# Message-passing GNN on one core: the last two node blocks of each step one behind the other, and block ends without a GpSimd drain

**Profiler page.** How to read it: one execution, slowest core, us unless ns; L and a number is a source line. 1 busy time by engine, 2 the same in 40 slices (tenths; PEclk the granted TensorE clock), 3 DMA queues, 4 the chain that set the end, 5 groups by cost and what they waited for, 6 DMA issues and landing times. The chain is left out here.

```text
span 2282.1 us, 45694 instructions
## 1 busy us (share of the span) xinstructions
PE 1835.2 (80%) x11074; PEld 1377.0 (60%) x11109; DVE 1168.6 (51%) x3577; ACT 766.0 (34%) x1493; POOL 1408.2 (62%) x1448
## 2 busy tenths in 40 slices
PE   3666689999868888877887888787887888888987
PEld 2443434444446666766765776666775676776775
DVE  8999976443333444444444444444444344444443
ACT  7888844444331222222221222222222111111111
POOL 1333344343057777777766777777775777777775
PEclk8998899999967888889877889889887887778776
DMA  4000044452054544545444444455443444444443
GB/s 89 0 0 0 0 100 117 116 119 53 1 144 125 133 132 127 138 131 137 131 118 107 124 137 137 132 133 136 131 130 102 129 126 128 122 123 128 119 126 95
DMA packets 244899, 243.77 MB, mean 107 GB/s; under 512 B 80027, under 2 KB 211386, under 8 KB 244834
## 3 DMA queue, kind: packets, MB, share of 16 engines
q1 hardware_dynamic: 204514, 160.32, 25.9%
q0 software_dynamic: 40320, 82.66, 14.5%
HBM read 203.78 MB, written 39.03 MB: 106 GB/s over the span
## 5 line engine op out<-in xcount | busy, mean ns | idle before, releaser
L1782 POOL DMA_INDIRECT shared<-src_table,idx x1224 | 1163.7, 951 | 399.3 <-issue 347.2
L1866 ACT ACTIVATE shared<-bank,b_col 128x512 f32<-128x512 f32 x312 | 214.2, 687 | 848.8 <-PE bank L1980 847.3
L1980 PE MATMUL bank<-ident,shared 128*128 128x128 f32 x1248 | 282.8, 318 | 212.2 <-DMA shared<-src_table,idx 209.7
L1989 PE MATMUL bank<-w,shared 128*128 128x128 f32 x2496 | 421.0, 323 | 2.6 <-ACT shared L1866 2.6
L1980 PEld LDWEIGHTS bank<-ident,shared 128*128 128x128 f32 x1248 | 189.0, 159 | 357.3 <-DMA shared<-src_table,idx 280.3
L1999 PEld LDWEIGHTS bank<-shared 128*128 128x128 f32 x2496 | 384.7, 234 | 30.4 <-issue 16.9
L1999 PE MATMUL bank<-shared 128*128 128x39 f32 x2496 | 379.8, 311 | 20.3 <-DVE shared L1619 17.4
L1989 PEld LDWEIGHTS bank<-w,shared 128*128 128x128 f32 x2496 | 381.9, 233 | 3.7 <-issue 3.7
L1619 DVE TENSOR_TENSOR shared<-bank,b_neg 128x512 f32<-128x512 f32 x312 | 215.3, 690 | 227.3 <-PE bank L1989 225.5
L1557 DVE COPY idx<-src_sb 128x4 int32 (+1 forms) x312 | 62.6, 201 | 385.9 <-PE bank L1980 372.2
L1969 PE MATMUL bank<-shared,w1c_pair 96*128 96x512 bf16 x624 | 218.9, 437 | 14.5 <-DMA shared<-edge_table 14.5
(11 more groups left out here) (239 smaller groups left out, 2083.0 us busy)
## 6 DMA issues: line engine op xcount, KB each, us to landing
shared<-edge_table SPq DMA_DIRECT2D x316, 192.0 KB
shared<-dst_short SPq DMA_DIRECT2D x316, 117.0 KB
shared<-src_table,idx POOLq DMA_INDIRECT x1224
edge_table<-x_nm SPq DMA_DIRECT2D x104, 128.0 KB, 2.4
shared<-dst_table SPq DMA_DIRECT2D x312, 29.2 KB
x_nm<-in_edge_q SPq DMA_DIRECT2D x13, 512.0 KB, 3.7
edge_table<-x_nm SPq DMA_DIRECT2D x104, 64.0 KB, 1.9
dst_table<-shared SPq DMA_DIRECT2D x47, 96.0 KB
```

Source lines behind the costliest of these rows:

```text
L1782: pool.indirect_dma_start(out=rows[:, j, :], out_offset=None, in_=frm, in_offset=bass.IndirectOffsetOnAxis(ap=by[:, j:j + 1].bitcast(U32), ...
L1866: act.activation(r1[:, k % 2, :], z[k % 2][:, :], ACT.Relu, bias=b1_col[:, 0:1]).then_inc(relu1_done, 1)
L1980: ins = pe.matmul(z[k % 2][:, t * P:(t + 1) * P], rows[:, k * TPC + t, :], ident[:, :], start=False, stop=(t == TPC - 1), is_transpose=True)
L1989: ins = pe.matmul(y[k % 2][:, t * P:(t + 1) * P], r1[:, k % 2, t * P:(t + 1) * P], w2[:, :], start=True, stop=True)
```

**Old kernel.**

| | before |
|---|---|
| median of 3 runs | 2276.72 us (2275.12 to 2289.49) |
| profiled execution | 2283.67 us, span 2282.1 us |
| TensorE matmuls busy | 1835.2 us, 80% |
| VectorE busy | 1168.6 us, 51% |
| ScalarE busy | 766.0 us, 34% |
| GpSimd busy | 1408.2 us, 62% |

**Reference program.**

```python
for _ in range(3):
    m_in = concatenate([h[src], h[dst], edge_attr], axis=-1)
    m = relu(relu(m_in @ msg_w1 + b1) @ msg_w2 + b2) @ msg_w3 + b3
    agg = segment_sum(m, dst, num_segments=n)
    u_in = concatenate([h, agg], axis=-1)
    upd = relu(relu(u_in @ upd_w1 + c1) @ upd_w2 + c2) @ upd_w3 + c3
    h = layernorm(h + upd) * ln_g + ln_b
x = x + h
```

**Modification.** Every phase now opens its block with `no_gpsimd_drain=True`. The last two blocks become TAIL and LAST, and each stage of the step's end is called for TAIL and then for LAST, with 128 columns each. LAST has its own half of the buffers in SBUF (`own`) and lies in PSUM banks 0 and 1, where TAIL uses 6 and 7. The waits that protect a reused buffer (`later`) are left out for LAST (`again`). The `own_part` matmul of TAIL moves from before the last `summed` to after it, and LAST's stands behind TAIL's `sums_part`. At the step's end ScalarE copies the feature columns (`keep_columns`) after `parts_of`. The stores are issued for each block by itself.

```diff
         def phase(name, gather=False):
-            with nc.Block(name) as block:
+            with nc.Block(name, no_gpsimd_drain=True) as block:
                 yield block
...
             z = [bank[0], bank[1]]
             y = [bank[2], bank[3]]
             acc = [bank[4], bank[5]]
-            hid1_sum, hid2_sum, products = bank[6][:, 0:2 * P], bank[6][:, 2 * P:4 * P], bank[6]
-            change, turned_rows = bank[7][:, 0:2 * P], bank[7][:, 2 * P:4 * P]
-
-            def nodes_of(n):
-                return (TAIL, 2) if isinstance(n, int) and n == TAIL else (n, 1)
+
+            LAST = BLOCKS - 1
             def part(buffer, n):
-                b, nb = nodes_of(n)
-                return buffer[:, bass.ds(b * P, nb * P)]
-
-            def width(n):
-                return nodes_of(n)[1] * P
+                return buffer[:, bass.ds(n * P, P)]
+
+            def half(n):
+
+                return 1 if isinstance(n, int) and n == LAST else 0
+
+            def own(n):
+                return slice(half(n) * P, (half(n) + 1) * P)
+
+            def sums1(n):
+                return bank[0 if half(n) else 6][:, 0:P]
+
+            def sums2(n):
+                return bank[0 if half(n) else 6][:, 2 * P:3 * P]
+
+            def both_of(n):
+                return bank[0 if half(n) else 6][:, 0:2 * P]
+
+            def change_of(n):
+                return bank[1 if half(n) else 7][:, 0:P]
+
+            def turned_of(n):
+                return bank[1 if half(n) else 7][:, 2 * P:3 * P]
...
+            def again(n):
+
+                return later(n) and not half(n)
...
                         def hidden_of(n):
                             dve.wait_ge(product1_done, n + 1)
-                            if later(n):
+                            if again(n):
                                 dve.wait_ge(relued, n)
-                            dve.scalar_tensor_tensor(out=hid1[:, 0:width(n)], in0=part(deg, n), scalar=b3u1b_col[:, 0:1],
-                                                     in1=hid1_sum[:, 0:width(n)], op0=ALU.mult, op1=ALU.add).then_inc(hidden1_done, 1)
+                            dve.scalar_tensor_tensor(out=hid1[:, own(n)], in0=part(deg, n), scalar=b3u1b_col[:, 0:1],
+                                                     in1=sums1(n), op0=ALU.mult, op1=ALU.add).then_inc(hidden1_done, 1)
...
                         def sums_of(n):
-                            nb = nodes_of(n)[1]
                             dve.wait_ge(product3_done, n + 1)
                             if s == 0:
                                 dve.wait_ge(based, n + 1)
-                            if later(n):
+                            if again(n):
                                 dve.wait_ge(normalised, n)
-                            dve.tensor_tensor(summed_h[:, 0:width(n)], base[:, 0:width(n)] if s == 0 else part(rows_old, n),
-                                              change[:, 0:width(n)], ALU.add).then_inc(updated, 1)
+                            dve.tensor_tensor(summed_h[:, own(n)], base[:, own(n)] if s == 0 else part(rows_old, n),
+                                              change_of(n), ALU.add).then_inc(updated, 1)
                             dve.wait_ge(updated, n + 1)
-                            if later(n):
+                            if again(n):
                                 dve.wait_ge(rooted, n)
                             dve.sem_inc(stats_begun, 1)
...
                         def normalise(n):
-                            nb = nodes_of(n)[1]
+                            t = half(n)
                             dve.wait_ge(rooted, n + 1)
-                            dve.reciprocal(rstd2[:, 0:nb], rstd2[:, 0:nb]).then_inc(inverted, 1)
+                            dve.reciprocal(rstd2[:, t:t + 1], rstd2[:, t:t + 1]).then_inc(inverted, 1)
                             dve.wait_ge(inverted, n + 1)
-                            if later(n):
+                            if again(n):
                                 dve.wait_ge(kept, n)
                                 if not last_step:
                                     dve.wait_ge(turned, n)
-                            for t in range(nb):
-                                ins = dve.tensor_scalar(norm[:, t * P:(t + 1) * P], summed_h[:, t * P:(t + 1) * P], mv2[:, t, 0:1],
-                                                        rstd2[:, t:t + 1], ALU.subtract, ALU.mult)
-                            ins.then_inc(normalised, 1)
+                            dve.tensor_scalar(norm[:, own(n)], summed_h[:, own(n)], mv2[:, t, 0:1], rstd2[:, t:t + 1],
+                                              ALU.subtract, ALU.mult).then_inc(normalised, 1)
...
                         def parts_of(n):
-                            nb = nodes_of(n)[1]
+                            t = half(n)
                             dve.wait_ge(first_parts, n + 1)
-                            left = dst_left[:, 0:nb, :]
-                            now = products[:, 0:2 * width(n)].rearrange("p (b v f) -> p b v f", v=2, f=P)[:, :, 1, :]
-                            if later(n):
+                            left = dst_left[:, t, :]
+                            now = both_of(n)[:, P:2 * P]
+                            if again(n):
                                 dve.wait_ge(third_parts, n)
-                            dve.tensor_tensor(left, now, dst_rows3[:, 0:nb, 0, :], ALU.subtract).then_inc(left_ready, 1)
+                            dve.tensor_tensor(left, now, dst_rows3[:, t, 0, :], ALU.subtract).then_inc(left_ready, 1)
                             dve.wait_ge(left_ready, n + 1)
-                            dve.tensor_copy(dst_rows3[:, 0:nb, 1, :], left).then_inc(second_parts, 1)
+                            dve.tensor_copy(dst_rows3[:, t, 1, :], left).then_inc(second_parts, 1)
                             dve.wait_ge(second_parts, n + 1)
-                            dve.tensor_tensor(dst_rows3[:, 0:nb, 2, :], left, dst_rows3[:, 0:nb, 1, :],
+                            dve.tensor_tensor(dst_rows3[:, t, 2, :], left, dst_rows3[:, t, 1, :],
                                               ALU.subtract).then_inc(third_parts, 1)
...
+                        for stage in [hidden_of, sums_of, normalise, keep] + [parts_of] * (not last_step):
+                            stage(TAIL)
+                            stage(LAST)
                         if not last_step:
-                            parts_of(TAIL)
                             tail_parts_of()
                     @block.gpsimd
...
                         def store(n):
-                            b, nb = nodes_of(n)
+                            t = half(n)
                             if last_step:
                                 sp.wait_ge(kept, n + 1)
-                                sp.dma_start(out[bass.ds(b * P, P), :], out_rows[:, 0, :]).then_inc(stored, 16)
-                                if nb == 2:
+                                if t:
                                     sp.dma_start(out[FULL * P:N, :], out_rows[0:REST, 1, :]).then_inc(stored, 16)
+                                else:
+                                    sp.dma_start(out[bass.ds(n * P, P), :], out_rows[:, 0, :]).then_inc(stored, 16)
                                 return
                             sp.wait_ge(src_rows_out, n + 1)
-                            if nb == 1:
-                                sp.dma_start(early_table[bass.ds(b * P + (1 + new * LOW), P), :], src_rows[:, 0, :]).then_inc(early_stored, 16)
-                            sp.dma_start(src_new[bass.ds(b * P, nb * P), :].rearrange("(b p) f -> p b f", p=P),
-                                         src_rows[:, 0:nb, :]).then_inc(stored, 16)
+                            if not isinstance(n, int) or n < TAIL:
+                                sp.dma_start(early_table[bass.ds(n * P + (1 + new * LOW), P), :], src_rows[:, 0, :]).then_inc(early_stored, 16)
+                            sp.dma_start(src_new[bass.ds(n * P, P), :], src_rows[:, t, :]).then_inc(stored, 16)
                             sp.wait_ge(third_parts, n + 1)
-                            sp.dma_start(dst_new[bass.ds(b * P, nb * P), :].rearrange("(b p) f -> p b f", p=P),
-                                         dst_rows3[:, 0:nb, :, :].rearrange("p b s f -> p b (s f)")).then_inc(stored, 16)
+                            sp.dma_start(dst_new[bass.ds(n * P, P), :],
+                                         dst_rows3[:, t, :, :].rearrange("p s f -> p (s f)")).then_inc(stored, 16)
...
                         def columns(n):
                             act.wait_ge(turned, n + 1)
-                            if later(n):
+                            if again(n):
                                 act.wait_ge(products_ready, n)
-                            act.activation(turned_now[:, 0:width(n)], turned_rows[:, 0:width(n)], ACT.Identity,
+                            act.activation(turned_now[:, own(n)], turned_of(n), ACT.Identity,
```

(115 more changed lines are left out.)

25 lines of the change are left out of this document (9 added, 16 removed).

**Estimate beforehand.** The edge loop carries nearly all the time; at step ends the dependent TensorE, VectorE and ScalarE chain sets the next start. Gains 4.0 + 0 + 1.2 = 5.2 us, from 2276.7 to 2271.5 us, range 2264 to 2279.

**Outcome.** Run time stayed within half a per cent, down by 0.24%.

The changed kernel takes 2273.89 us as a median of 20 runs (2269.88 to 2278.70); the kernel before, in 20 runs beside it, takes 2279.53 us (2274.09 to 2289.49). The ratio is 0.9976, with a 95% interval of 0.9966 to 0.9985: 5.5 us less (2279.53 x 0.0024), between 3.4 and 7.8 us. Forecast were 5.2 us less.

What follows compares the result with a forecast made beforehand.

Steps and rivals of the forecast that it cites:

- three terms: First two step ends 4.0 us in all, last step's end 0, block ends without the drain 1.2 us; sum 5.2 us.
- First two ends: At each of the first two step ends, overlapping the last two blocks saves 2.0 us, 4.0 in all.
- 3.1 us of savings: Per step end: update matmuls 0.6 us, products about 1.0, other three TensorE stages, ScalarE and VectorE some 1.5.
- 1.1 for queueing: Per step end, 1.1 us taken back for VectorE's statistics and normalise queue and the last block's later u1a product.
- 1.03 us for one block's products: Step-end products matmuls cost 2.07 us for the pair of blocks, 1.03 each; a loop block took 0.68.
- The last end: In the last step, VectorE's three additions and multiplications, run twice with their fixed cost, eat the lead: 0 gain.
- The drain: At phase ends, GpSimd being idle long before, dropping the drain saves 0.2 us per phase, six phases, 1.2 us.
- The feared other side: Last-block waits or doubled semaphore hops cost 1 us at each of three ends, drain worth nothing: 2280 us.

**Why the prediction was right in its sum, and which terms of it were not.**

The change made the kernel faster by 5.5 us (ratio 0.9976, 0.9966 to 0.9985); 5.2 us were forecast, with 2271.5 us against the measured 2273.89. The time forecast started from a median of 3 runs, 2276.72 us, where 20 runs gave 2279.53. The sum held, but none of its three terms did, and that they met is in part luck: the gain of the two blocks was forecast too small, and against it stand a gain of the drain that was not there in this form and a wait for GpSimd that had not been thought of.

**The main cause: the last two blocks overlap at the step ends.** After the last window addition nothing is left but a chain from TensorE to VectorE to ScalarE and back for 256 nodes, and cut into two blocks of 128 each engine works on one block while the next engine has the other. In the first step's end, at a granted TensorE clock of 0.50 (1.2 GHz) both times, the stretch from the start of the last window addition to VectorE's last instruction fell from 15.36 to 12.77 us, 2.6 us less, although VectorE is busy 1.3 us longer in that step end (7.66 for 6.37 us). With the drain put back into the changed kernel the same stretch took 12.75 and 12.77 us, so this part belongs to the two blocks and not to the drain; in all traces it took 12.75 to 12.83 us in six ends with two blocks at a clock of 0.50, and 13.78 to 14.65 us in five ends with the blocks together even at clocks of 0.57 to 0.62. The change also reorders two operations, and neither can be the cause: the last block's own u1a product stood before the window addition and now stands behind it, which can only lengthen the chain, and ScalarE's copy of the feature columns, now moved to the end, had been off the chain, since ScalarE still waited 1.72 us for TensorE's products after it.

**First two ends, forecast at 2.0 us each, 4.0 in all: under-sized.** It is 2.6 us in the first end up to VectorE's last instruction; in the second the clock differed (0.57 before, 0.74 after), so its 3.5 us are no price. The forecast was 3.1 us of savings less 1.1 for queueing behind the first block and for the last block's own u1a product. The trace divides the 2.6 otherwise: from the window addition to the start of the products matmuls 9.69 us became 7.65, from there to ScalarE's first reading of a product 2.11 became 1.26 (0.85, forecast 1.0), and from there to VectorE's last instruction 3.56 became 3.86, since VectorE's work stands in a queue there. Which part of the 3.1 and the 1.1 was mis-sized this does not say. The forecast also set 1.03 us for one block's products beside 0.68 for a block in the loop; that difference is the clock (0.50 in the step end, 1.00 in the loop), not the halving.

The halves pay a fixed cost again. A VectorE addition over 256 columns took 0.43 us in the trace, over 128 columns 0.29: halved work costs two thirds. The Trainium skill's page "VectorE: DVE Perf Modes", section "The TRN2 errata — SBUF-src ops pay a fixed extra latency per instruction", gives (N + 151) / 0.96 ns for such an addition, 424 and 291 ns by estimate; the trace agrees, with 426 ns and 291 to 293 ns for the last addition of the last step.

**The last end, forecast at 0: wrong.** The step that failed is the claim that VectorE's three multiplications and additions per block, run twice, eat the lead. With the last step alone in two blocks, VectorE's first addition to the updated rows came 4.04 us after the window addition instead of 5.63, a lead of 1.6 us, and VectorE's work behind it took 4.65 us for 4.05, so that it ate only 0.6. The end took 12.88 us instead of 14.36, both at a clock of 0.50: 1.0 us less up to VectorE's last instruction (8.69 for 9.68), and 0.5 us less behind it, 0.4 of them because the second store no longer queues behind the first.

**The drain, forecast at 0.2 us for each of six phases: wrong in form.** The premise was that GpSimd had long been idle at a phase end. Where that is so, no gain is seen: 2.22 us pass from VectorE's last instruction of the first step to its first of the second with the drain, 2.23 us without. At the end of the last phase ahead of the message steps the semaphores are cleared 1.14 us after the last landing in each of the four traces with the drain, and 1.22 to 1.23 us after it in each of the four without. What sets a step's end is the later of two tails behind transfers, each counted from its landing (the last semaphore update of the transfer in the trace). Behind the last store it is 1.8 to 1.9 us with and without the drain, save once 2.25 us; the store landed 0.1 to 1.1 us after VectorE's last instruction, which gives the gap of mostly 2.2 us after VectorE. Behind GpSimd's last gather it is 1.8 us without the drain and 3.8 to 4.9 us with it. In one execution whose first step had the old form, GpSimd ended 1.4 us ahead of VectorE and VectorE still waited 5.36 us. With ten memsets ahead of the early gathers, so that GpSimd was last, the kernel took 2283.13 us without the drain and 2290.14 us with it.

**The two parts work on each other.** The two blocks bring VectorE's end nearer to GpSimd's, and the drain can then take some of the gain. With the drain put back VectorE waited 2.47 and 2.87 us after its last instruction instead of 2.2; the 2.47 us fit the drain (the next step began 4.85 us after the last gather's landing), the 2.87 us do not: there the last store landed 1.08 us after VectorE, and the next step began 1.79 us after that. Even without the drain the changed kernel's second end is set by GpSimd (3.82 us of waiting, gathers ended at 1734.69, VectorE at 1734.21), which gives 1.6 us back. The forecast had no term for this. What the blocks alone could bring by these stretches is 2.6 + 2.6 + 1.5 = 6.7 us, with the first end's 2.6 taken for the second too; less 1.6 this is 5.1, near the measured 5.5. This is an estimate from single traces.

**What stays open.** How the 5.5 us divide on average could not be resolved by time. With the drain removed alone the kernel took 0.9987 of its time before (0.9971 to 1.0002), with the two blocks alone 0.9991 (0.9977 to 1.0005): 3.0 and 2.1 us, each with an interval that holds zero. So that the two blocks shorten the step ends is shown by the stretches, and that they make the whole kernel faster without the other part is not. The share of the drain depends on how often GpSimd's end comes close, and each kernel has one trace, which shows one case. The feared other side, doubled waits between engines that cost more than the halves save, did not appear: every step end compared at the same clock was shorter.

**What to carry to other kernels.**

A tail of dependent stages on several engines, with nothing left to overlap it, can get shorter when its work is cut in two, even though the engines are busy longer, as here; price it from the same operation at both sizes, in the trace at the same clock. A phase end is the latest of several tails: for each engine add to its last instruction what must follow it, the landing of its transfers and the drain too, and take the maximum, since a cost that one trace hides behind a slower engine shows as soon as that engine is made faster or another comes late. The engine that is written beside a wait need not be the one waited for: look up when the transfers landed before blaming an engine. When executions of one kernel differ by more than the effect, compare stretches that begin and end with named instructions rather than whole spans.

**What the runs showed of the hardware that had not been expected.**

- When the gathers were the last to land, the next step's first VectorE instruction came 1.78 to 1.82 us after the landing without a drain (3.32 to 3.34 us after the last gather instruction's end), and 4.85, 4.84, 4.85 and 3.82 us after it with one.
- The drain reaches back over a store that lands later. In two drained ends the last gather had landed 0.3 and 2.6 us ahead of the last store, and the next step came 4.84 and 4.85 us after the gather, which is 4.5 and 2.2 us after the store, not 1.8.
- A store can be the last thing a step waits for. With the two blocks and the drain the last store of the second end landed 2.74 us after its issue, where it took 1.72 us in the first end; all of its semaphore updates but one had come 1.0 us sooner (1739.69 and 1740.69).
- The granted clock at a step end differs between executions (0.50 to 0.74) and the chain's length goes with it: up to VectorE's last instruction, two ends of the changed kernel took 12.77 us at 0.50 and 11.2 us at 0.74, and TensorE was busy 7.75 us in the one and 5.26 in the other.
